# Attention followed by a quantised feed-forward network on one core: product with V in two halves, key and query parts earlier, maxima 26 heads ahead

## The chip, the core and the metric

The kernel runs on one core of one Trainium2 chip. The metric is the device time in microseconds (us) of one execution of the whole program. Engines are named PE (TensorE), DVE (VectorE), ACT (ScalarE), POOL (GpSimd) and SP (SyncE, which here only issues DMAs); each works through its own list of instructions in order, and they meet only through semaphores.

## What is computed

```python
def _L0_xattn_ref(Q, K, V):
    # D_MODEL = 256, N_HEADS = 16, D_K = 16
    q = Q.reshape(B, S, N_HEADS, D_K).transpose(0, 2, 1, 3)   # k and v alike
    scores = jnp.einsum('bhqd,bhkd->bhqk', q, k) / sqrt(D_K)
    attn = jax.nn.softmax(scores, axis=-1)
    out = jnp.einsum('bhqk,bhkd->bhqd', attn, v)
    return out.transpose(0, 2, 1, 3).reshape(B, S, D_MODEL)

x = x + _L0_xattn_ref(_layernorm(x, axis=-1), ctx_1024, ctx_1024)
x = x + _L0_ffn_ref(_layernorm(x, axis=-1), w_gate, w_up, w_down)
```

There are 16 batch items of 256 rows and 256 columns, in float32. `_L0_ffn_ref` quantises its input, its hidden values and its three weights blockwise to FP4 and computes silu(gate) * up, then the down projection, with 704 hidden columns.

## The kernel before

The attention runs first, one step per batch item, then the feed-forward part in tiles of 128 rows. A step of the attention has 16 places, written (g, j) with g and j from 0 to 3; head h = 4g + j. Every engine walks through the same 16 places and does at each what its own `attention_step` lists there. Steps are numbered by the item whose scores they compute; steps -3 to -1 only prepare. Steps 0 to 12 still prepare an item (LEAD = 3 items ahead), steps 13 to 15 do not. Step 15 also turns the weights of the feed-forward part into its operands.

At each place PE does the following.

- `scores` (L1005): two matmuls of the scores of head h into one of three banks SC. It waits until ACT has done the exponential of the head three before.
- `max_scores` (L1019): two matmuls of the scores of a head that lies AHEAD = 22 places further on, into one of two banks MX. DVE takes the row maxima of it (`maximum`, L678, tile MF), and the second next `max_scores` waits for that. With 22, the heads of the next item end at place (2,1), and those of the item after it begin at (2,2), for which the DMAs of its stacks KS and QS must have landed.

ACT takes the exponential of each head (`exp`, L531, tile P). Other work hangs on single places:

- `keys` 0, 1, 2 and `queries` 0, 1, 2 on PE (L944 transposes, L951 subtracts): the float32 keys and queries of an item are split into three bf16 parts in the banks TA and TB. Between them ACT copies each part out (`part_out`, L522, tiles KP and QP): `keys` 1 waits for part 0 to be out, `keys` 2 for part 1. SP then stacks the parts by twelve DMAs into KS and QS.
- `values` (L1037): the product of one group of four heads with V, tile PV. It is eight matmuls, for k = 0 and k = 1 (the two halves of the keys) four of 32 columns each, which lie side by side in the array. float32 takes two passes, so the trace has 16 records in four waves of four. `values` waits for the exponentials of its group of four heads; its first group also waits until PV has been copied out (`evacuate`, L540, tile OT).
- `outputs` 0 and 1 on PE (L988), `denominators` and `output` on DVE (L728, L734): the product is transposed back and divided by its sum.
- `maxima_high`, `maxima_low`, `maxima_out` on DVE (L708, L713, L721) and `maxima` on PE (L976): the row maxima are turned into two more rows of QS, by a DMA, for the scores of the next step.
- `weight_maxima` (L756), `weight_limits`, `weight_inverses` and `round_weights` on DVE, an Abs on ACT (L560) and four operations on POOL quantise a slice of the weights in each step. POOL also copies the keys (L404, KN) and adds the output to x.

The order on each engine is written out by hand. These are the four lines of PE on which the order of `values` rests:

```python
for n, at in enumerate(((0, 3), (1, 1), (1, 3))):      # places of keys 0, 1, 2
for n, at in enumerate(((1, 3), (2, 3), (3, 2))):      # places of queries 0, 1, 2
if (g, j) == ((0, 2), (1, 1), (2, 2), (3, 3))[g]:
    values(st, g)
```

Of the kernel before, what the change touches and what calls it, by code (L numbers as in the profile page):

```python
# [13 lines left out]
H, DK = 16, 16  # L14
QT = S // 128
# [5 lines left out]
HG = 4  # L21
# [12 lines left out]
ROWS = PROD + 2  # L34
RING = 4
IDENTS, CONSTS = 4, 9
AHEAD = 22
LEAD = 3
SCALE, GRID = 1, 0

# [51 lines left out]
def program(nc, x, ctx_in, wg_in, wu_in, wd_in, out):  # L92
# [6 lines left out]
    with es:  # L99
# [25 lines left out]
        KP = [sb(f"KP{r}", [128, 3, 512], bf16) for r in range(2)]  # L125
# [20 lines left out]
        VA = [sb(f"VA{r}", [128, QT, H, 32]) for r in range(2)]  # L146
        P = [sb(f"P{r}", [128, HG, QT, S]) for r in range(2)]
# [24 lines left out]
        PV = pb("PV", [128, 2, S])  # L172
# [4 lines left out]
        TA, TB = T[:, 0, :], T[:, 1, :]  # L177
# [337 lines left out]
        def _(act):  # L515
            def part_out(parts, bank, n, tr, out_sem, st):

                rs = st.slot(LEAD - 2, RING)
                act.wait_ge(tr, st.times(LEAD, 3, n + 1))
                if n == 0 and st.first + LEAD >= 2:  # L520
                    act.wait_ge(stacked[rs], st.turn(LEAD - 2, RING, 192))
                nc.scalar.activation(parts[:, n, :], bank, ACT.Copy).then_inc(out_sem, 1)  # L522
# [24 lines left out]
            def attention_step(st):  # L547
                if st.first == -LEAD:
                    first_step(st)
                    return  # L550
                for g in range(NG):
                    for j in range(HG):
                        exp(st, g, j)
                        for n, at in enumerate(((0, 3), (1, 1), (1, 2))):
                            if (g, j) == at and st.has(LEAD):
                                part_out(KP[st.slot(LEAD, 2)], TA, n, k_tr, k_out, st)
                        if (g, j) == (0, 3) and st.has(GRID):
                            act.wait_ge(w_scaled, st.times(GRID, 1, 1))
                            act.wait_ge(w_grid, st.times(GRID, 2))
                            nc.scalar.activation(WC[:, :], wslice(st, GRID), ACT.Abs, scale=MAGIC).then_inc(w_abs, 1)  # L560
                        if (g, j) == (0, 2) and st.has(-1):
                            evacuate(st, -1, 1)
                        for n, at in enumerate(((2, 1), (2, 3), (3, 3))):
                            if (g, j) == at and st.has(LEAD):
                                part_out(QP[st.slot(LEAD, 2)], TB, n, q_tr, q_out, st)
                        if (g, j) == (3, 1) and st.has(0):
                            evacuate(st, 0, 0)
                        if st.first == B - 1 and HG * g + j < LOTS:
                            weights_out(HG * g + j)
# [96 lines left out]
        def _(dve):  # L666
# [92 lines left out]
            def weight_limits(st):  # L759
                limits(wmax[:, :], wscale[st.slot(SCALE, 2)][:, :], winv[:, :], w_seq, 4, 1, st, SCALE)  # L760
# [14 lines left out]
            def attention_step(st):  # L775
                for g in range(NG):
                    for j in range(HG):
                        maximum(st, g, j)
                        if (g, j) == (0, 1) and st.has(LEAD):
                            statistics(st)  # L780
                        if (g, j) == (0, 1) and st.has(LEAD):
                            aggregate(st)
                        if (g, j) == (1, 1) and st.has(SCALE):
                            weight_maxima(st)
                        if (g, j) == (2, 3) and st.has(SCALE):
                            weight_limits(st)
                        if (g, j) == (3, 1) and st.has(SCALE):
                            weight_inverses(st)
                        if (g, j) == (1, 0) and st.has(LEAD):
                            normalise(st, 0)  # L790
                        if (g, j) == (1, 0) and st.has(LEAD):
                            normalise(st, 1)
                        if (g, j) == (2, 2) and st.has(1):
                            maxima_high(st)
                            maxima_low(st)
                        if (g, j) == (2, 3) and st.has(1):
                            maxima_out(st)
                        if (g, j) == (2, 1) and st.has(-1):
                            denominators(st, 0)
                            output(st, 0)  # L800
                        if (g, j) == (3, 2) and st.has(-1):
                            denominators(st, 1)
                            output(st, 1)
                        if (g, j) == (1, 3) and st.has(GRID):
                            round_weights(st)
                        if st.first == B - 1 and HG * g + j < LOTS:
                            weights_out(HG * g + j)
# [130 lines left out]
        def _(pe):  # L938
# [32 lines left out]
            def maxima(st):  # L971
                pe.wait_ge(m_parts, st.times(1, 1, 1))
                pe.wait_ge(k_out, st.times(LEAD, 3, 3) if st.has(LEAD) else 3 * B)
                pe.wait_ge(o_norm, st.times(-1, 2, 1))
                for q in range(QT):
                    last = nc.tensor.transpose(TA16[0:2 * H, q * 128:(q + 1) * 128],  # L976
                                               MP[st.slot(1, 2)][:, q, :, :].rearrange("p a h -> p (a h)"), identb[:, :])
                last.then_inc(m_tr, 1)

            def outputs(st, q):  # L980
                pe.wait_ge(pv_out, st.times(-1, 2, 2))

                pe.wait_ge(k_out, st.times(LEAD, 3, 3) if st.has(LEAD) else 3 * B)
                pe.wait_ge(o_norm, st.times(-1, 2, q))
                if q == 1 and st.has(1):
                    pe.wait_ge(mt_ready, st.times(1, 1, 1))
                for g in range(NG):
                    last = nc.tensor.transpose(TA[:, g * 128:(g + 1) * 128],  # L988
                                               OT[st.slot(-1, 2)][:, g, q * 128:(q + 1) * 128], ident[:, :])
                last.then_inc(o_tr, 1)  # L990
# [29 lines left out]
                                            KS[r][0:PROD, h, :], start=True, stop=True)  # L1020
                last.then_inc(mx_ready, 1)

            def values(st, g):


                off, g = (0, g - 1) if g else (-1, NG - 1)
                if not st.has(off):
                    return
                r = st.slot(off, 2)
                pe.wait_ge(exp_done, st.times(off, H, HG * (g + 1)))  # L1030
                if g == 0:
                    pe.wait_ge(v_ready, st.times(off, 1, 1))
                if g % 2 == 0:
                    pe.wait_ge(pv_out, st.times(off, 2, g // 2))
                for k in range(QT):
                    for j in range(HG):
                        last = nc.tensor.matmul(PV[32 * j:32 * (j + 1), g % 2, :], VA[r][:, k, HG * g + j, :],  # L1037
                                                P[g % 2][:, j, k, :], start=(k == 0), stop=(k == QT - 1))
                last.then_inc(pv_done, 1)

            def transpose_weights(n):

# [15 lines left out]
            def attention_step(st):  # L1058
                if st.first == -LEAD:
                    first_step(st)  # L1060
                    return
                for g in range(NG):
                    for j in range(HG):
                        scores(st, g, j)
                        max_scores(st, g, j)
                        for n, at in enumerate(((0, 3), (1, 1), (1, 3))):
                            if (g, j) == at and st.has(LEAD):
                                keys(st, n)
                        for n, at in enumerate(((1, 3), (2, 3), (3, 2))):
                            if (g, j) == at and st.has(LEAD):  # L1070
                                queries(st, n)
                        if (g, j) == (2, 3) and st.has(1):
                            maxima(st)
                        if (g, j) == (2, 1) and st.has(-1):
                            outputs(st, 0)
                        if (g, j) == (3, 1) and st.has(-1):
                            outputs(st, 1)
                        if st.first == B - 1 and HG * g + j < LOTS:
                            transpose_weights(HG * g + j)
                        if (g, j) == ((0, 2), (1, 1), (2, 2), (3, 3))[g]:  # L1080
                            values(st, g)

            def term(dst, x, w, chunks, first=False, last=False):

# [150 lines left out]
```

## Time and profile before

| | us |
|---|---|
| median of 3 runs | 541.95 |
| the three runs | 541.03, 541.95, 543.9 |
| the profiled execution | 541.95 |
| span of its profile, first to last instruction | 540.2 |
| of it up to the first scores of item 0 | 40.3 |
| steps 1 to 12, first scores of item 1 to first scores of item 13 | 181.1 |
| steps 13, 14, 15 | 14.28, 13.25, 16.82 |

The profile gives for each engine its busy time, and for single instructions start and length. A record on DVE or ACT is longer than the distance to the next one, as the end of one overlaps the start of the next, so what an instruction costs is read from start to start. Idle time of an engine is shown in brackets behind a row, with the engine that ended it. Some matmul records are missing in the trace: of the L951 matmuls 37 of 64 are there, while the weight load of every one is.

### The profile page before, as it was taken

The numbers are of one execution on the slowest core, as the hardware profiler recorded it, in microseconds if no ns is written. First come the engines' busy times: TensorE is split into PE (matmuls) and PEld (weight loads), VectorE is DVE, ScalarE is ACT, GpSimd is POOL, SyncE is SP. The second block draws the span as 40 slices with busy tenths as digits, with TensorE's granted clock in tenths as the row PEclk, the third lists the DMA queues.
The fourth block names the chain that finished last, engine by engine and source line by source line (L and its number), as shares of the span: only waits on it lengthen the run. The fifth ranks groups of instructions, "written<-read, shape, count | busy, mean of one in ns | idle before, by whom it ended". The sixth has DMA issues, their size and how long they took to land.

```text
span 540.2 us, 13895 instructions
## 1 busy us (share of the span) xinstructions
PE 494.7 (92%) x4105; PEld 396.8 (73%) x4132; DVE 453.2 (84%) x1175; ACT 361.0 (67%) x707; POOL 269.9 (50%) x391
## 2 busy tenths in 40 slices
PE   3759999999999999999886799999999999999996
PEld 2326666666666666665454699999999999999996
DVE  3668999999999999989655788888998888898764
ACT  3227888888888888887683356666556666656653
POOL 5203444554444544433415466676666666666543
PEclk9999999999999999999995999999999999999999
DMA  6795545454455544440000000000000000000000
GB/s 197 195 222 146 143 137 148 121 156 131 134 149 156 142 131 138 118 118 2 4 1 0 2 12 21 21 19 16 13 19 19 19 19 19 10 19 20 21 21 30
DMA packets 43799, 40.63 MB, mean 75 GB/s; under 512 B 4728, under 2 KB 43512, under 8 KB 43768
## 3 DMA queue, kind: packets, MB, share of 16 engines
q1 hardware_dynamic: 43768, 40.26, 26.6%
q8 instruction: 15, 0.25, 0.2%
q14 instruction: 16, 0.13, 0.1%
HBM read 10.55 MB, written 4.19 MB: 27 GB/s over the span
## 4 chain that ended last, share of the span: by engine, by line
PE 57%; DVE 21%; issue 11%; SPq 3%; POOL 2%; DMA 2%; ACT 2%; DVEq 1%; POOLq 0%; ACTq 0%
PE SC L1086 21%; PE PV L1086 12%; DVE MF L678 12%; PE PV L1037 4%; PE SC L1005 4%; PE T L1111 4%; PE MX L1019 4%; PE T L1116 2%; DVE stats L686 2%; DVE QN L699 2%; PE T L988 1%; PE SC L1111 1%; DMA QS<-QP 1%; SPq L291 1%; DVE MP L708 1%
## 5 line engine op out<-in xcount | busy, mean ns | idle before, releaser
L678 DVE TENSOR_REDUCE MF<-MX 128x2 f32<-128x512 f32 x256 | 167.4, 684 | 18.3 <-PE MX L1019 17.7
L531 ACT ACTIVATE P<-SC 128x512 f32<-128x512 f32 x256 | 142.6, 605 | 25.3 <-PE SC L1005 24.4
L1019 PE MATMUL MX<-KS,QS 96*128 96x256 bf16 x512 | 103.8, 287 | 10.2 <-DMA QS<-QP 5.4
L1005 PE MATMUL SC<-QS,KS 98*128 98x256 bf16 x512 | 99.6, 277 | 0.2 <-DMA QS<-MT 0.2
L480 POOL TENSOR_TENSOR HQ<-HN,hscale 128x704 f32<-128x704 f32 x31 | 43.1, 1391 | 60.7 <-DVE HN L835 60.7
L1037 PE MATMUL PV<-P,VA 128*32 128x256 f32 x1024 | 69.4, 389 | 2.7 <-ACT OT L540 0.8
L1019 PEld LDWEIGHTS MX<-KS,QS 96*128 96x128 bf16 x512 | 47.0, 100 | 32.5 <-DVE MF L678 18.6
L610 ACT ACTIVATE HH<-T 128x768 fp32r<-128x768 f32 x31 | 25.2, 813 | 67.0 <-PE T L1111 67.0
L1005 PEld LDWEIGHTS SC<-QS,KS 98*128 98x128 bf16 x512 | 43.7, 98 | 33.7 <-ACT P L531 13.6
L1086 PE MATMUL SC<-WH,XH 128*128 128x352 f32 x256 | 68.1, 348 | 0.0
L1086 PE MATMUL SC<-WH,XL 128*128 128x352 f32 x256 | 62.5, 326 | 0.0
L1086 PE MATMUL SC<-WL,XH 128*128 128x352 f32 x256 | 62.3, 325 | 0.0
L1037 PEld LDWEIGHTS PV<-P,VA 128*32 128x32 f32 x1024 | 27.1, 110 | 26.2 <-issue 8.2
L1086 PEld LDWEIGHTS SC<-WL,XH 128*128 128x128 f32 x256 | 45.3, 191 | 0.0
L1086 PEld LDWEIGHTS SC<-WH,XL 128*128 128x128 f32 x256 | 45.1, 190 | 0.1
L467 POOL TENSOR_TENSOR HN<-HN,hinv 128x704 f32<-128x704 f32 x31 | 43.1, 1391 | 1.0 <-DVE hinv L925 0.9
L432 POOL TENSOR_TENSOR W<-W,WC 128x288 f32<-128x288 f32 (+1 forms) x16 | 12.7, 796 | 59.1 <-DVE WC L767 59.1
L1086 PEld LDWEIGHTS SC<-WH,XH 128*128 128x128 f32 x256 | 41.0, 193 | 1.6
L815 DVE TENSOR_TENSOR HN<-SC,SG 128x352 f32<-128x352 f32 x64 | 33.3, 520 | 10.4 <-PE SC L1086 9.4
L522 ACT ACTIVATE KP<-T 128x512 bf16<-128x512 f32 x48 | 29.0, 603 | 18.2 <-PE T L944 9.5
L579 ACT ACTIVATE SG<-SC 128x352 f32<-128x352 f32 x64 | 29.4, 460 | 16.2 <-PE SC L1086 11.7
L522 ACT ACTIVATE QP<-T 128x512 bf16<-128x512 f32 x48 | 29.6, 616 | 13.8 <-PE T L951 13.1
(134 smaller groups left out, 1018.8 us busy)
## 6 DMA issues: line engine op xcount, KB each, us to landing
KS<-KP SPq DMA_DIRECT2D x96, 128.0 KB, 2.4
QS<-QP SPq DMA_DIRECT2D x96, 128.0 KB, 2.4
X<-in_x SPq DMA_DIRECT2D x16, 256.0 KB, 2.8
C<-in_ctx SPq DMA_DIRECT2D x16, 256.0 KB, 3.1
out<-OB SPq DMA_DIRECT2D x32, 128.0 KB, 1.7
W<-in_L_ffn_w_down SPq DMA_DIRECT2D x1, 704.0 KB, 6.2
W<-in_L_ffn_w_gate SPq DMA_DIRECT2D x1, 640.0 KB, 4.5
W<-in_L_ffn_w_up SPq DMA_DIRECT2D x1, 640.0 KB, 4.9
```

The costliest lines, as they stand in the source:

```text
L467: nc.gpsimd.tensor_tensor(blocks(HN[r][:, :]), blocks(HN[r][:, :]), each(hinv[r][:, :]), ALU.mult).then_inc(hm_ready, 1)
L480: nc.gpsimd.tensor_tensor(blocks(HQ[r][:, 0:FI]), blocks(HN[r][:, :]), each(hscale[r][:, :]), ALU.mult).then_inc(hq_ready, 1)
L522: nc.scalar.activation(parts[:, n, :], bank, ACT.Copy).then_inc(out_sem, 1)
L531: nc.scalar.activation(P[g % 2][:, j, :, :], SC[h % 3][:, :, :], ACT.Exp, scale=0.25).then_inc(exp_done, 1)
L579: nc.scalar.activation(SG[a][:, :], G, ACT.Silu).then_inc(silu_done, 1)
L678: nc.vector.tensor_reduce(MF[st.slot(off, 2)][:, :, h:h + 1], MX[h % 2][:, :, :], AX.X, ALU.max, negate=True).then_inc(mx_done, 1)
L815: nc.vector.tensor_tensor(HN[st.slot(0, 2)][:, a * FH:(a + 1) * FH], U, SG[a][:, :], ALU.mult).then_inc(h_done, 1)
L1005: last = nc.tensor.matmul(SC[h % 3][:, k, :], KS[r][0:ROWS, h, k * 128:(k + 1) * 128], QS[r][0:ROWS, h, :], start=True, stop=True)
L1019: last = nc.tensor.matmul(MX[h % 2][:, q, :], QS[r][0:PROD, h, q * 128:(q + 1) * 128], KS[r][0:PROD, h, :], start=True, stop=True)
L1037: last = nc.tensor.matmul(PV[32 * j:32 * (j + 1), g % 2, :], VA[r][:, k, HG * g + j, :], P[g % 2][:, j, k, :], start=(k == 0), stop=(k == ...
L1086: mm = nc.tensor.matmul(dst, x[:, c, :], w[:, c, :], start=(first and i == 0), stop=(last and i == len(chunks) - 1))
L1111: return nc.tensor.matmul(dst, src, ident[:, :], start=first, stop=False, is_transpose=True, skip_group_check=True)
```

## The change

It touches only the attention part, and no instruction's shape.

- AHEAD goes from 22 to 26, so that at place (1,1) the heads of the next item end, and at (1,2) those of the item after it begin.
- `values` is called twice per group: at (g,1) the four matmuls (eight records) of k = 0, at (g,3) those of k = 1. Before it was called once, at (0,2), (1,1), (2,2), (3,3).
- PE does `keys` 0, 1, 2 at (0,0), (0,3), (1,1) in place of (0,3), (1,1), (1,3), and `queries` at (1,2), (2,1), (3,0) in place of (1,3), (2,3), (3,2). `maxima` goes from (2,3) to (2,0) and `outputs` 0 from (2,1) to (2,2), behind `maxima` instead of ahead of it; its waits are changed to match.
- ACT copies the key parts out at (0,1), (1,0), (1,2) in place of (0,3), (1,1), (1,2), the query parts at (1,3), (2,2), (3,1) in place of (2,1), (2,3), (3,3). Abs goes from (0,3) to (0,0), the two `evacuate` from (0,2) and (3,1) to (0,3) and (2,3).
- DVE does `weight_limits` at (1,2), `weight_inverses` at (2,3), the maxima's steps at (1,2) and (2,0), and the first `output` at (2,3).

```diff
-AHEAD = 22
+AHEAD = 26
...
-                for k in range(QT):
-                    for j in range(HG):
-                        last = nc.tensor.matmul(PV[32 * j:32 * (j + 1), g % 2, :], VA[r][:, k, HG * g + j, :],
-                                                P[g % 2][:, j, k, :], start=(k == 0), stop=(k == QT - 1))
-                last.then_inc(pv_done, 1)
+                for j in range(HG):
+                    last = nc.tensor.matmul(PV[32 * j:32 * (j + 1), g % 2, :], VA[r][:, k, HG * g + j, :],
+                                            P[g % 2][:, j, k, :], start=(k == 0), stop=(k == QT - 1))
+                if k == QT - 1:
+                    last.then_inc(pv_done, 1)
...
-                        if (g, j) == ((0, 2), (1, 1), (2, 2), (3, 3))[g]:
-                            values(st, g)
+                        if j == 1:
+                            values(st, g, 0)
+                        if j == 3:
+                            values(st, g, 1)
```

On PE, in the steady loop, place (1,1) reads before, from its `max_scores` to the scores of (1,2) (SC is `scores`, MX is `max_scores`, T<-KP is `keys` 1 or 2, PV is `values`):

```order
L1019 MATMUL MX<-KS,QS 128x256 [waits mx_done]
L1019 MATMUL MX<-KS,QS 128x256
L959 ISA
L951 MATMUL T<-KP,negidentb 128x512 [waits k_out]
L1030 REGISTER_ALU
L1032 ISA [waits exp_done]
L1034 REGISTER_ALU [waits v_ready]
L1037 MATMUL PV<-P,VA 32x256 [waits pv_out]
L1037 MATMUL PV<-P,VA 32x256 x7
L1005 MATMUL SC<-QS,KS 128x256 [waits exp_done]
```

`keys` 1 and one whole `values` stand here. In the changed kernel the same place reads:

```order
L1019 MATMUL MX<-KS,QS 128x256 [waits mx_done]
L1019 MATMUL MX<-KS,QS 128x256
L959 REGISTER_ALU
L951 MATMUL T<-KP,negidentb 128x512 [waits k_out]
L1031 REGISTER_ALU
L1033 ISA [waits exp_done]
L1035 REGISTER_ALU [waits v_ready]
L1037 MATMUL PV<-P,VA 32x256 [waits pv_out]
L1037 MATMUL PV<-P,VA 32x256 x3
L1005 MATMUL SC<-QS,KS 128x256 [waits exp_done]
```

The matmul of L951 here is now `keys` 2, which needs key part 1 where `keys` 1 needed part 0, and behind it stands half a `values`.

On ACT, from the exponential of (0,2) up to that of (1,0), which is the next row, the order before is this (P is `exp`, OT is `evacuate`, KP is `part_out`, WC is Abs):

```order
L531 ACTIVATE P<-SC 128x512 [waits sc_ready]
L537 REGISTER_ALU
L540 ACTIVATE OT<-PV 128x512 [waits pv_done]
L528 REGISTER_ALU
L531 ACTIVATE P<-SC 128x512 [waits sc_ready]
L519 REGISTER_ALU
L522 ACTIVATE KP<-T 128x512 [waits stacked3,k_tr]
L558 REGISTER_ALU
L559 REGISTER_ALU [waits w_scaled]
L560 ISA [waits w_grid]
L560 ACTIVATE WC<-W 128x288
L528 REGISTER_ALU
```

In the changed kernel, from the exponential of (0,3) to that of (1,1), it is this:

```order
L531 ACTIVATE P<-SC 128x512 [waits sc_ready]
L537 REGISTER_ALU
L540 ACTIVATE OT<-PV 128x512 [waits pv_done]
L528 REGISTER_ALU
L531 ACTIVATE P<-SC 128x512 [waits pv_done,sc_ready]
L519 REGISTER_ALU
L522 ACTIVATE KP<-T 128x512 [waits k_tr]
L528 REGISTER_ALU
L531 ACTIVATE P<-SC 128x512 [waits sc_ready]
```

The copy of PV now stands behind the exponential of (0,3), and key part 1 is copied out right behind the exponential of (1,0), not behind that of (1,1).

## Rows read from the trace of the kernel before

**Rows 1.** The page: busy time per engine, and the chain that ended last.

```profile
PE 494.7 (92%) x4105; PEld 396.8 (73%) x4132; DVE 453.2 (84%) x1175; ACT 361.0 (67%) x707; POOL 269.9 (50%) x391
PE 57%; DVE 21%; issue 11%; SPq 3%; POOL 2%; DMA 2%; ACT 2%; DVEq 1%; POOLq 0%; ACTq 0%
```

**Rows 2.** Busy time by stage: stretch, length, PE, PEld, DVE, ACT, POOL, clock, DMA.

```profile
56.01:237.11 181.10, 172.43 (x1781) 115.16 (x1801) 173.36 (x408) 152.98 (x301) 83.70 (x131) 1.00 0.49 138
...
237.11:251.39 14.28, 13.43 (x143) 8.01 (x139) 12.50 (x29) 9.92 (x20) 4.74 (x8) 1.00 0.21 57
251.39:264.64 13.25, 12.38 (x131) 6.94 (x127) 10.85 (x29) 9.89 (x19) 4.66 (x8) 1.00 0.01 3
```

**Rows 3.** PE in order of time, one `values` of a steady step: start, length.

```profile
155.45 0.38 PE L1005 MATMUL SC<-QS,KS 98*128 98x256 bf16 x2
155.67 0.38 PE L1019 MATMUL MX<-KS,QS 96*128 96x256 bf16 x2
155.99 1.07 PE L1037 MATMUL PV<-P,VA 128*32 128x256 f32 x16
156.99 0.39 PE L1005 MATMUL SC<-QS,KS 98*128 98x256 bf16 x2
...
158.01 0.28 PE L976 MATMUL T<-identb,MP 128*32 128x128 bf16 x2 [0.41 <-DVE MP L713]
158.23 0.39 PE L1005 MATMUL SC<-QS,KS 98*128 98x256 bf16 x2
```

**Rows 4.** PE in order of time, from the last wave of one `values` into the next step.

```profile
161.42 0.40 PE L1037 MATMUL PV<-P,VA 128*32 128x256 f32 x4
161.75 0.39 PE L1005 MATMUL SC<-QS,KS 98*128 98x256 bf16 x2
...
162.64 0.38 PE L1005 MATMUL SC<-QS,KS 98*128 98x256 bf16 x2
163.15 0.39 PE L1019 MATMUL MX<-KS,QS 96*128 96x256 bf16 x2
```

**Rows 5.** ACT in order of time, the stretch around `evacuate`.

```profile
163.23 0.60 ACT L531 ACTIVATE P<-SC 128x512 f32<-128x512 f32 x1
164.61 0.60 ACT L540 ACTIVATE OT<-PV 128x512 f32<-128x512 f32 x1 [0.78 <-PE PV L1037]
165.11 0.59 ACT L531 ACTIVATE P<-SC 128x512 f32<-128x512 f32 x1
165.58 0.60 ACT L522 ACTIVATE KP<-T 128x512 bf16<-128x512 f32 x1
```

**Rows 6.** PE in order of time, the same stretch.

```profile
163.47 1.07 PE L1037 MATMUL PV<-P,VA 128*32 128x256 f32 x16
164.48 0.39 PE L1005 MATMUL SC<-QS,KS 98*128 98x256 bf16 x2
...
166.09 0.39 PE L1019 MATMUL MX<-KS,QS 96*128 96x256 bf16 x2
```

**Rows 7.** ACT, the exponential of (1,2), whose scores began at 152.59.

```profile
153.02 0.60 ACT L531 ACTIVATE P<-SC 128x512 f32<-128x512 f32 x1
```

**Rows 8.** PE, the scores to which it belongs.

```profile
152.59 0.39 PE L1005 MATMUL SC<-QS,KS 98*128 98x256 bf16 x2
```

**Rows 9.** DVE in order of time, end of one step and start of the next.

```profile
160.25 0.64 DVE L678 TENSOR_REDUCE MF<-MX 128x2 f32<-128x512 f32 x1
...
161.16 0.42 DVE L734 TENSOR_TENSOR onrm<-T,rden 128x256 f32<-128x256 f32 x1
161.50 0.68 DVE L678 TENSOR_REDUCE MF<-MX 128x2 f32<-128x512 f32 x1
162.40 1.29 DVE L678 TENSOR_REDUCE MF<-MX 128x2 f32<-128x512 f32 x2 [0.22 <-PE MX L1019]
```

**Rows 10.** PE before the first scores (40.33), where it waits for a stack.

```profile
35.23 1.04 PE L1019 MATMUL MX<-KS,QS 96*128 96x256 bf16 x4 [4.12 <-DMA QS<-QP]
...
40.33 0.60 PE L1005 MATMUL SC<-QS,KS 98*128 98x256 bf16 x2 [0.21 <-DMA QS<-MT]
```

**Rows 11.** SP in order of time, the stack of queries of a steady step.

```profile
161.88 3.80 SPq L291 DMA_DIRECT2D QS<-QP  x6
```

**Rows 12.** The page's DMA issues: count, size of one, us from issue to landing.

```profile
QS<-QP SPq DMA_DIRECT2D x96, 128.0 KB, 2.4
```

More of the change, by code:

```diff
@@ L553, in attention_step @@
                         exp(st, g, j)
[L554 to L557, printed above, removed]
+                        if (g, j) == (0, 0) and st.has(GRID):
                             act.wait_ge(w_scaled, st.times(GRID, 1, 1))
@@ L560, in attention_step @@
                             nc.scalar.activation(WC[:, :], wslice(st, GRID), ACT.Abs, scale=MAGIC).then_inc(w_abs, 1)
-                        if (g, j) == (0, 2) and st.has(-1):
+                        for n, at in enumerate(((0, 1), (1, 0), (1, 2))):
+                            if (g, j) == at and st.has(LEAD):
+                                part_out(KP[st.slot(LEAD, 2)], TA, n, k_tr, k_out, st)
+                        if (g, j) == (0, 3) and st.has(-1):
                             evacuate(st, -1, 1)
-                        for n, at in enumerate(((2, 1), (2, 3), (3, 3))):
+                        for n, at in enumerate(((1, 3), (2, 2), (3, 1))):
                             if (g, j) == at and st.has(LEAD):
                                 part_out(QP[st.slot(LEAD, 2)], TB, n, q_tr, q_out, st)
-                        if (g, j) == (3, 1) and st.has(0):
+                        if (g, j) == (2, 3) and st.has(0):
                             evacuate(st, 0, 0)
@@ L784, in attention_step @@
                             weight_maxima(st)
+                        if (g, j) == (1, 2) and st.has(SCALE):
+                            weight_limits(st)
                         if (g, j) == (2, 3) and st.has(SCALE):
-                            weight_limits(st)
-                        if (g, j) == (3, 1) and st.has(SCALE):
                             weight_inverses(st)
@@ L792, in attention_step @@
                             normalise(st, 1)
-                        if (g, j) == (2, 2) and st.has(1):
+                        if (g, j) == (1, 2) and st.has(1):
                             maxima_high(st)
                             maxima_low(st)
-                        if (g, j) == (2, 3) and st.has(1):
+                        if (g, j) == (2, 0) and st.has(1):
                             maxima_out(st)
-                        if (g, j) == (2, 1) and st.has(-1):
+                        if (g, j) == (2, 3) and st.has(-1):
                             denominators(st, 0)
@@ L973, in maxima @@
                 pe.wait_ge(k_out, st.times(LEAD, 3, 3) if st.has(LEAD) else 3 * B)
-                pe.wait_ge(o_norm, st.times(-1, 2, 1))
+                pe.wait_ge(o_norm, st.times(-1, 2))
                 for q in range(QT):
@@ L984, in outputs @@
                 pe.wait_ge(o_norm, st.times(-1, 2, q))
-                if q == 1 and st.has(1):
+                if q == 0 and st.has(1):
                     pe.wait_ge(mt_ready, st.times(1, 1, 1))
@@ L1021, in max_scores, with values @@
                 last.then_inc(mx_ready, 1)
-            def values(st, g):
+            def values(st, g, k):
                 off, g = (0, g - 1) if g else (-1, NG - 1)
@@ L1029, in values @@
                 r = st.slot(off, 2)
[L1030 to L1034, printed above, removed]
-                for k in range(QT):
-                    for j in range(HG):
-                        last = nc.tensor.matmul(PV[32 * j:32 * (j + 1), g % 2, :], VA[r][:, k, HG * g + j, :],
-                                                P[g % 2][:, j, k, :], start=(k == 0), stop=(k == QT - 1))
-                last.then_inc(pv_done, 1)
+                if k == 0:
+                    pe.wait_ge(exp_done, st.times(off, H, HG * (g + 1)))
+                    if g == 0:
+                        pe.wait_ge(v_ready, st.times(off, 1, 1))
+                    if g % 2 == 0:
+                        pe.wait_ge(pv_out, st.times(off, 2, g // 2))
+                for j in range(HG):
[3 more added lines that the diff above has]
+                    last.then_inc(pv_done, 1)
             def transpose_weights(n):
@@ L1065, in attention_step @@
                         max_scores(st, g, j)
-                        for n, at in enumerate(((0, 3), (1, 1), (1, 3))):
+                        for n, at in enumerate(((0, 0), (0, 3), (1, 1))):
                             if (g, j) == at and st.has(LEAD):
                                 keys(st, n)
-                        for n, at in enumerate(((1, 3), (2, 3), (3, 2))):
+                        for n, at in enumerate(((1, 2), (2, 1), (3, 0))):
                             if (g, j) == at and st.has(LEAD):
                                 queries(st, n)
-                        if (g, j) == (2, 3) and st.has(1):
+                        if (g, j) == (2, 0) and st.has(1):
                             maxima(st)
-                        if (g, j) == (2, 1) and st.has(-1):
+                        if (g, j) == (2, 2) and st.has(-1):
                             outputs(st, 0)
```

## The prediction

> **What bounds the kernel now.** I read the page first: PE is busy 92% of the span and holds 57% of the chain, DVE 84% and 21% [rows 1]. Then the stages. Steps 1 to 12 of the attention take 181.1 us, 15.09 each, and in them PE is busy 172.4 and DVE 173.4 [rows 2]. So two engines are nearly full at once, and a change of the order can gain only what they wait for each other. Third, I read single starts of a steady step (161.75 to 176.79, 15.04 long) to see how much that is. PE goes from `scores` to `max_scores` in 0.22, and from there to the next in 0.22 [rows 3]. It is late in four places: `maxima` waits for DVE, shown as 0.41, of which 0.26 is real, as a missing L951 matmul (0.22 from start to start, taken as the pair's cadence) lies in it [rows 3]; a `max_scores` starts 0.51 after its `scores` instead of 0.22, because DVE still reads the bank after a whole `values` [rows 4]; two more are late by 0.06 (one is at 166.09 [rows 6], 0.28 behind its `scores` at 165.81). That is 0.6 in a step, so PE needs 14.44. DVE waits 0.22 in a step and sometimes on itself [rows 9], so it needs about 14.8.
>
> **Product with V in halves.** From the start of the last `max_scores` to the next `scores` is 1.32, of which 0.22 would be there without `values`: one `values` costs 1.10 [rows 3]. Its four waves come 0.22 apart (1.07 for the group less 0.40 for the last record is 0.67 for three), 0.88 in all. The other 0.22 lies at the ends: PV starts 0.32 after `max_scores`, 0.10 late [rows 3], and `scores` starts 0.33 after the last wave, 0.11 late [rows 4]. Two halves have two waves each and both ends twice: 2 x (0.44 + 0.22) = 1.32, which is 0.22 more; with the third digit of the starts 0.23. Four groups make 0.92 in a step. It lies on PE, which has 0.6 to spare, so at least 0.3 of it is visible whatever else improves. The instructions at the ends are between full-width work and 32-column work; `maxima`, also 32 columns wide, loses time on its way out too (158.01 to 158.23 for two short matmuls [rows 3]).
>
> The Trainium skill, TensorEngine Tiling (Array Packing), Key Properties, says that a change of the tiling mode drains the engine, which makes both ends a price of each visit and gives the sum below. Were the ends a price of the semaphore wait ahead of `values`, which the second half lacks, the sum would be lower; that is the third rival.
>
> **Key parts.** `keys` 2 now stands at (1,1) and needs key part 1, which ACT copies out behind the exponential of (1,0). Count from the start of the scores of (1,0). PE does four steps of 0.22 and is ready for `keys` 2 at 0.88. ACT: the last wave of the half `values` at (0,3) started 0.33 earlier [rows 4]. `evacuate`, which now follows it at once, starts about 0.44 after the last wave (the wave at 163.47 + 0.67 = 164.14 less rounding, the copy at 164.61, so 0.45 to 0.47 [rows 5, 6]), that is at 0.12. The exponential of (1,0) follows 0.50 later, at 0.62, and the copy of key part 1 0.47 after that, at 1.09; it takes 0.60 [rows 5]. With 0.05 for the semaphore `keys` 2 starts at 1.74 and PE has waited 0.86. Without `evacuate` the exponential would start 0.43 after its scores [rows 7, 8] and the wait would be 0.68. The exponential is done before `keys` 2 in both orders; what is new is that only one place lies between `scores` of (1,0) and the need. Before there were two between part 1 and `keys` 2, and PE did not wait. Behind `keys` 2 stand a half `values` and all later scores, so the engine that has the most work stands still. DVE covers none of it: it holds `max_scores` of (1,1) up by 0.17 at most.
>
> **What goes away.** The gap between two `max_scores` around a `values` shrinks from 1.54 to 1.10, less than two maxima of DVE (0.61 each: two take 1.29 and one 0.68 [rows 9]), so the late `max_scores` [rows 4] goes. `maxima` gets a place more and its wait goes too. With PE slower, DVE has slack anyway. `keys` 0 at (0,0) needs the last `output` of DVE, which ends 1.33 after the start of the maximum of (3,2) (160.25 to 161.58 [rows 9]); laid against PE it is late by 0.1. So a steady step is 14.44 + 0.92 + 0.86 + 0.1 = 16.3; adding the instructions one by one gives 16.2. I take 1.2 over 15.09 (0.3 without the key wait), and 12 x 1.2 = 14.4.
>
> **What costs nothing.** The query parts have half a `values` or an `outputs` between exponential and need: slack 0.5 or more. The second `evacuate`, at (2,3), ends 0.8 before its `values`. POOL and Abs are early enough: POOL is busy less than half [rows 2] and the inverse it waits for comes two places sooner. SP's stack of queries starts two places sooner and is needed four places sooner: 3.8 for six issues and 2.4 to land [rows 11, 12] end some 1.5 before `max_scores` of (1,2) in a step of 16.2. If that cover is gone, PE waits at (1,2) for the DMA.
>
> **AHEAD.** Four more heads of maxima come ahead of the first scores. They stand behind the stack that lands at 35.23 [rows 10], and DVE takes 0.61 each there, so the first scores come 2.4 later, less the 0.2 that these wait for a DMA now: +2.2 (bounds 0, if DVE and PE overlap better, and 3.4, if each costs the 0.85 per head of the six between 35.23 and 40.33 [rows 10]). Step 0 has three groups in halves and the key wait without `evacuate`: +0.8. Step 13 has no keys; PE falls to about 13.7 with the halves (14.44 + 0.92 less 1.76 for the two transposes at 0.44 and four subtractions at 0.22), and DVE stops starving: -0.6 of its 14.28 [rows 2]. Step 14 has four heads of maxima less (0.9 on PE, 2.4 on DVE) and then runs at the pace of ACT and PE: about 11.9 for 13.25 [rows 2], -1.3. Step 15 is a chain between PE, ACT and DVE on the weights: +0.3. The feed-forward part does not change.
>
> **The sum.** Against the profiled execution (541.95, span 540.2, 1.75 around it; it is also the median of the runs): 14.4 + 0.8 + 2.2 - 0.6 - 1.3 + 0.3 = +15.8, so 557.7.
>
> **Rivals.** First, the key wait is hidden: DVE's statistics at (0,1) or an earlier start of ACT put PE no further ahead than part 1. For it speaks that PE and DVE were locked together; against it that PE, now the slowest, arrives early. Then a step is 15.4, and the sum is 12 x 0.35 + 0.3 + 2.2 - 0.6 - 1.3 + 0.3 = +5.1: 547. Second, the query stack is late at (1,2), or more than one copy of ACT holds PE: 0.4 or more in each step, 562 and above. Against it speaks the slack of 1.5. Third, the ends of `values` belong to the wait in front of it and not to the change of width: 0.1 in place of 0.92 per step and PE at 15.4 to 15.5 with the key wait, which is the first rival's sum less what the halves cost in steps 13 to 15: about 546. Against it speaks that the end at the way out is there too, where no wait differs. Fourth, on the other side: the halves let DVE run without a stop and PE's added time stays below the 0.6 that it waits now. The point of decision is that 0.6: with 0.1 for the halves and no key wait PE needs 14.6, DVE 14.8 decides, and the step is 0.25 to 0.3 shorter, 12 x -0.27 + 2.2 - 0.6 - 1.3 = -2.9: 539.
>
> **How the numbers follow.** A measurement of this kernel can tell about 0.5% (2.7 us) from no change. Forecast 0.55, first rival 0.20, second 0.07, third 0.08, fourth 0.10. The forecast itself spans 552 to 561 by the bounds of the start (0 to 3.4) and the key wait (0.68 to 0.86). To hold 8 in 10 the range must take in the first rival: 546 to 561. Faster by over 0.5% is most of the fourth (0.08); within 0.5% is the rest of it and the low ends of the first and third (0.10); slower is 0.82.
>
> **What would show it.** Right: steps of about 16.2 between first scores; PV records in groups of eight with `scores` 0.33 behind the second wave and PV 0.32 behind `max_scores`; an idle of about 0.9 ahead of the weight load of L951 at (1,1), released by ACT KP; DVE idle over 1 in a step; first scores near 42.5. Wrong: steps at or below 15.4, PV halves that follow at 0.22 without ends, or `keys` 2 back to back with `max_scores`. My weakest numbers are the key wait, which hangs on where ACT stands after `evacuate`, and the first 45 us.

## The result, and the profile after

| | before | changed |
|---|---|---|
| median of 4 runs, us | 542.92 (541.03 to 544.59) | 561.97 (560.26 to 563.6) |
| span of the profiled execution | 540.2 | 561.5 |
| first scores of item 0 | 40.3 | 44.7 |
| steps 1 to 12 | 181.1 | 198.4 |
| steps 13, 14, 15 | 14.28, 13.25, 16.82 | 14.43, 12.34, 16.91 |

The changed kernel is slower, by a factor of 1.0364 (95% interval 1.033 to 1.0397), 19 us by the medians. The direction was forecast, and the predicted 557.7 is 4.3 short of the 561.97, which lies 1 us above the range (546 to 561).

Busy time per engine and the chain, from the page of the changed kernel, where [rows 1] stood:

```profile
PE 518.8 (92%) x4132; PEld 386.5 (69%) x4132; DVE 453.3 (81%) x1175; ACT 366.8 (65%) x707; POOL 270.7 (48%) x391
PE 81%; issue 5%; ACT 4%; SPq 3%; DVE 2%; POOL 2%; DMA 2%; ACTq 0%; DVEq 0%; POOLq 0%
```

DVE held 21% of the chain before and holds 2% now: PE alone decides. Busy time by stage, with the columns of [rows 2]:

```profile
60.72:259.16 198.44, 192.40 (x1800) 105.63 (x1801) 172.93 (x408) 157.63 (x300) 83.53 (x129) 1.00 0.46 126
```

DVE does the same 173 us of work, now spread over 198. PE is shown busy 20 us longer for the same matmuls; a part of this is only that 19 more of their records are there (1800 for 1781), as on the page (4132 for 4105, with 4132 weight loads in both).

The place (1,0) to (1,2) in one steady step of the changed kernel, PE in order of time:

```profile
163.13 0.64 PE L1037 MATMUL PV<-P,VA 128*32 128x256 f32 x8
163.71 0.39 PE L1005 MATMUL SC<-QS,KS 98*128 98x256 bf16 x2
163.96 0.39 PE L1019 MATMUL MX<-KS,QS 96*128 96x256 bf16 x2
164.19 0.38 PE L1005 MATMUL SC<-QS,KS 98*128 98x256 bf16 x2
164.56 0.39 PE L1019 MATMUL MX<-KS,QS 96*128 96x256 bf16 x2
165.47 0.39 PE L951 MATMUL T<-KP,negidentb 128*128 128x512 bf16 x1 [0.52 <-ACT KP L522]
165.79 0.64 PE L1037 MATMUL PV<-P,VA 128*32 128x256 f32 x8
166.36 0.39 PE L1005 MATMUL SC<-QS,KS 98*128 98x256 bf16 x2
```

Three things are to be seen. `keys` 2 (L951) starts 0.91 behind `max_scores` where 0.22 would do, and ACT ends that idle time with a copy of KP. The `max_scores` at 163.96 and 164.56 are late by 0.03 and 0.15. And the half `values` takes 0.57 from its start to the next scores, for 0.44 of waves. This is where ACT was meanwhile:

```profile
163.84 0.60 ACT L540 ACTIVATE OT<-PV 128x512 f32<-128x512 f32 x1 [0.39 <-PE PV L1037]
164.33 0.59 ACT L531 ACTIVATE P<-SC 128x512 f32<-128x512 f32 x1
164.81 0.60 ACT L522 ACTIVATE KP<-T 128x512 bf16<-128x512 f32 x1
```

ACT waits for the half product, copies PV, takes the exponential of (1,0), and only then copies key part 1. Counted from the scores of (1,0) at 163.71, these start at 0.13, 0.62 and 1.10.

### The profile page after: what moved, and what is told of

Read it like the earlier page. It is cut to its first block, busy times and chain, and to the rows that moved or that the text cites. A ratio compares the mean times of both kernels' runs of the same rounds, so it can differ in the third digit from the quotient of the medians.

```text
span 561.5 us, 13946 instructions
## 1 busy us (share of the span) xinstructions
PE 518.8 (92%) x4132; PEld 386.5 (69%) x4132; DVE 453.3 (81%) x1175; ACT 366.8 (65%) x707; POOL 270.7 (48%) x391
## 4 chain that ended last, share of the span: by engine, by line
PE 81%; issue 5%; ACT 4%; SPq 3%; DVE 2%; POOL 2%; DMA 2%; ACTq 0%; DVEq 0%; POOLq 0%
PE SC L1089 20%; PE PV L1037 12%; PE PV L1089 12%; PE SC L1005 11%; PE MX L1019 9%; PE T L1114 4%; PE T L944 3%; PE T L951 3%; PE T L988 3%; PE T L1119 2%; ACT KP L522 2%; ACT P L531 1%; DMA QS<-QP 1%; SPq L291 1%; PE SC L1114 1%
## 5 line engine op out<-in xcount | busy, mean ns | idle before, releaser
L678 DVE TENSOR_REDUCE MF<-MX 128x2 f32<-128x512 f32 x256 | 170.0, 687 | 37.8 <-PE MX L1019 34.8
L531 ACT ACTIVATE P<-SC 128x512 f32<-128x512 f32 x256 | 148.0, 599 | 45.2 <-PE SC L1005 43.2
L1019 PE MATMUL MX<-KS,QS 96*128 96x256 bf16 x512 | 104.2, 288 | 11.9 <-DMA QS<-QP 8.2
L1037 PE MATMUL PV<-P,VA 128*32 128x256 f32 x1024 | 82.4, 395 | 0.0
L1005 PEld LDWEIGHTS SC<-QS,KS 98*128 98x128 bf16 x512 | 39.1, 98 | 58.6 <-ACT P L531 31.9
L1019 PEld LDWEIGHTS MX<-KS,QS 96*128 96x128 bf16 x512 | 47.8, 101 | 33.5 <-DVE MF L678 17.1
L1037 PEld LDWEIGHTS PV<-P,VA 128*32 128x32 f32 x1024 | 20.4, 108 | 28.9 <-issue 28.3
```

The lines of the kernel that those rows point to most:

```text
L531: nc.scalar.activation(P[g % 2][:, j, :, :], SC[h % 3][:, :, :], ACT.Exp, scale=0.25).then_inc(exp_done, 1)
L678: nc.vector.tensor_reduce(MF[st.slot(off, 2)][:, :, h:h + 1], MX[h % 2][:, :, :], AX.X, ALU.max, negate=True).then_inc(mx_done, 1)
L1005: last = nc.tensor.matmul(SC[h % 3][:, k, :], KS[r][0:ROWS, h, k * 128:(k + 1) * 128], QS[r][0:ROWS, h, :], start=True, stop=True)
L1019: last = nc.tensor.matmul(MX[h % 2][:, q, :], QS[r][0:PROD, h, q * 128:(q + 1) * 128], KS[r][0:PROD, h, :], start=True, stop=True)
```

## The experiments

Every kernel was compared with the kernel before on the same chip, whose median was 543.6, 544.5 and 544.2 in the three groups. "Step" is the mean length of steps 1 to 12, from scores to scores: 15.09 in the kernel before, 16.54 in the changed one.

**Halves joined.** The changed kernel, with this edit:

```diff
-                        if j == 1:
-                            values(st, g, 0)
                         if j == 3:
+                            values(st, g, 0)
                             values(st, g, 1)
```

> The changed kernel with the two halves of the product with V side by side again, at (g,3); all else as changed. In the changed kernel's trace each half starts 0.20 behind the last matmul before it and the scores start 0.31 behind the second wave, so one visit fewer is worth 0.23. Theory (the ends belong to the change between full-width and 32-column matmuls): four visits fewer in a step, steps of 15.5 to 15.7 in place of 16.54, total 561.97 - 16 x 0.92 = about 547. Rival (the halves pay back part of it, since DVE no longer starves between two max_scores): DVE waits come back and the steps stay at 16.0 or above, total 554 or more. The idle ahead of keys 2 at (1,1) should be unchanged in both.

Measured 552.47 us, ratio 1.0152 (1.0128 to 1.0176), step 15.66. The steps are where the theory put them, 0.87 shorter. The total is 5 above it. The theory counted 0.92 for all 16 steps, and the profiled execution gives it in fewer: step 0 is 0.3 longer, steps 13 and 14 are 0.7 shorter each, and step 15 went up, from 16.9 to 18.3. That last one is not the order in the main, but TensorE's clock. From 278.41 to 281.82, inside step 15, it was granted at 0.50, its lower level of 1.2 GHz (1.00 is 2.4 GHz). PE was busy through all of it, so it can have cost up to half of the 3.4 us, an estimate. A whole `values` took 1.93 there, and the next one, at 1.00 again, 1.07:

```profile
279.03 1.93 PE L1037 MATMUL PV<-P,VA 128*32 128x256 f32 x16
...
284.93 1.07 PE L1037 MATMUL PV<-P,VA 128*32 128x256 f32 x16
```

Just before the clock fell, PE had stood idle for 2.01 us in one piece, waiting for DVE. Of the eleven traces, the four with 3.4 to 6.8 us at 0.50 in step 15 take 17.9 to 19.0 for it (this run, and below both edits, queries 0 later and AHEAD alone), and the seven with none take 16.3 to 16.9. The feed-forward part is 1.4 longer too, of which more at the end.

The wait for the key part is still there (`T L951 <- ACT KP` in the list of waits: PE and the weight loads), and PE's waits at `max_scores` grew. From the waits in steps 1 to 12: who waited for whom, us in total, times, longest.

```profile
PEld T L951 <- ACT KP L522: 9.6, 12, 0.9
PEld MX L1019 <- DVE MF L678: 9.5, 28, 0.7
```

In the changed kernel the second of these is 5.1. So a part of what joining saves does come back as waits for DVE, as the rival has it, but the smaller part.

**Key part earlier.** The changed kernel, with ACT copying key part 1 behind the exponential of (0,3) and ahead of `evacuate`:

```diff
-                        for n, at in enumerate(((0, 1), (1, 0), (1, 2))):
+                        for n, at in enumerate(((0, 1), (0, 3), (1, 2))):
```

> The changed kernel with one line of ACT changed: key part 1 is copied out at (0,3), ahead of the copy of PV, in place of behind the exponential of (1,0). Theory (PE stands still at keys 2 because the part comes late): its idle of about 0.6 to 0.7 in each of 13 steps goes, steps 15.9, total about 553 to 554. Rival (PE is held there by DVE or by the exponential anyway, so the wait only moves to the next max_scores or scores): steps above 16.3, total 560 or more.

Measured 554.67 us, ratio 1.0198 (1.0179 to 1.0218), step 15.90: the step as the theory said, the total 0.7 above it. One copy, moved by one place on ACT, is worth 0.64 in a step and 7.3 us by the medians. No wait of L951 for ACT is left in steps 1 to 12, and no other takes its place: those at `max_scores` are 4.9 us where they were 5.1.

**Both.**

> Both of the two edits before. Theory: the two prices add, as both lie on PE, until DVE decides at 14.8: steps of 14.9 to 15.1, as before the change, and what is left is the later start, total 543 to 546. Rival (they overlap, one covers the other): steps of 15.4 or more, total 550 or more.

Measured 548.88 us, ratio 1.0116 (1.0083 to 1.0148), step 15.51. The rival holds for the steps, and the total lies between the two, with step 15 at 18.4 by the lower clock. Of the 0.64 of the key part only 0.15 is left when the halves are joined. The trace names what took its place, PE in order of time at (1,1) and (1,2):

```profile
171.07 0.38 PE L951 MATMUL T<-KP,negidentb 128*128 128x512 bf16 x1
171.29 0.38 PE L1005 MATMUL SC<-QS,KS 98*128 98x256 bf16 x2
171.51 0.38 PE L1019 MATMUL MX<-KS,QS 96*128 96x256 bf16 x2
172.27 0.55 PE L944 MATMUL T<-ident,QN 128*128 128x128 f32 x3 [0.38 <-DVE QN L699]
```

`keys` 2 now follows at once, but `queries` 0, also moved a place sooner by the change, waits 0.5 for the normalised queries of DVE. In the changed kernel, and in the one with the key part alone earlier, no wait at `queries` 0 is in the list: there half a `values` stands in front of it at (1,1), so PE comes later.

**Queries 0 later, on top of both.**

```diff
-                        for n, at in enumerate(((1, 2), (2, 1), (3, 0))):
+                        for n, at in enumerate(((1, 3), (2, 1), (3, 0))):
```

> The changed kernel with the two halves joined at (g,3), key part 1 out at (0,3) ahead of the copy of PV, and also queries 0 back from (1,2) to (1,3). In the run without this last edit PE waited 0.5 in a step at queries 0 for the normalised queries of DVE, and the steps were 15.5. Theory: this was the next wait behind the two found; without it steps of 15.0 to 15.2, total 543 to 546, the rest being the start. Rival (DVE is late for all of PE there, the wait only goes to max_scores of (1,3)): steps stay at 15.4 or above.

Measured 553.37 us, ratio 1.0173 (1.012 to 1.0226), step 15.83: the theory is wrong and the rival right, and the step even grew by 0.3. PE no longer waits at `queries` 0, but at `max_scores`, from the waits in steps 1 to 12:

```profile
PEld MX L1019 <- DVE MF L678: 21.3, 41, 1.0
PE MX L1019 <- DVE MF L678: 8.2, 12, 0.8
```

DVE has statistics, two normalisations and the maxima of the weights between (0,1) and (1,1), and PE, which is let past `queries` 0, meets it at the next bank. The two traces also show why the step grew. PE in order of time from (1,1) to (1,3), and DVE beside it:

```profile
174.63 0.38 PE L951 MATMUL T<-KP,negidentb 128*128 128x512 bf16 x1
...
175.29 0.38 PE L1005 MATMUL SC<-QS,KS 98*128 98x256 bf16 x2
176.42 0.39 PE L1019 MATMUL MX<-KS,QS 96*128 96x256 bf16 x2 [0.75 <-DVE MF L678]
176.65 0.60 PE L944 MATMUL T<-ident,QN 128*128 128x128 f32 x4
177.18 1.07 PE L1037 MATMUL PV<-P,VA 128*32 128x256 f32 x16
...
174.86 0.91 DVE L699 TENSOR_SCALAR QN<-X,mv,rstd 128x256 f32 x2
175.68 0.69 DVE L678 TENSOR_REDUCE MF<-MX 128x2 f32<-128x512 f32 x1
```

With `queries` 0 at (1,2), PE waits until the two QN are done and then transposes them while DVE takes the next maximum. With `queries` 0 at (1,3), PE waits for the QN and for that maximum as well, and has the transposes still before it. From `keys` 2 to the whole `values` it takes 2.55 here and 2.23 before (171.07 to 173.30), which is the 0.32 of the step. So the early `queries` 0 filled a wait for DVE with work.

**Halves in the kernel before.** This pays for the second visit and adds none of the new waits:

```diff
                         scores(st, g, j)
+                        if (g, j) == ((0, 2), (1, 1), (2, 2), (3, 3))[g]:
+                            values(st, g, 0)
                         max_scores(st, g, j)
...
                         if (g, j) == ((0, 2), (1, 1), (2, 2), (3, 3))[g]:
-                            values(st, g)
+                            values(st, g, 1)
```

> The kernel before with each product with V in two halves around the max_scores of the same place (first half between scores and max_scores, second half behind them, where the whole stood); nothing else moves. So the price of a visit is paid twice with none of the new waits of the changed kernel. Theory: 0.9 more of PE in a step, of which at most the present waits for DVE (0.3 a step, at the max_scores behind or ahead of values) are paid back; steps of 15.7 to 16.0 in place of 15.09, total 551 to 555. Rival (the visits are cheap and what slowed the changed kernel is its waits and its start): steps at or below 15.3, total 546 or less. First scores near 40.3 and the stack landed near 35.2, as both stand ahead of any product.

Measured 547.11 us, ratio 1.0051 (1.0029 to 1.0073), step 15.41. Both had the size wrong; the prediction's own floor for PE, 14.44 + 0.92 = 15.36, has it nearly right. The ends are as large as around a whole product, also at the second half, which has no wait in front of it. PE in order of time:

```profile
164.69 0.40 PE L1037 MATMUL PV<-P,VA 128*32 128x256 f32 x4
165.02 0.39 PE L1019 MATMUL MX<-KS,QS 96*128 96x256 bf16 x2
165.34 0.64 PE L1037 MATMUL PV<-P,VA 128*32 128x256 f32 x8
165.91 0.39 PE L1005 MATMUL SC<-QS,KS 98*128 98x256 bf16 x2
```

0.33 from the second wave of the first half to `max_scores`, 0.32 from there to the second half, as in [rows 3, 4]. PE spends 0.9 more in a step and gives up most of the 0.6 that it waited: the late `max_scores` of (0,2) is gone, and PE's wait at `maxima` is 0.6 us in steps 1 to 12 where it was 5.4 (`PE T L976 <- DVE MP`). So 0.32 is left to be seen.

**One product in halves.** The same, for (3,3) alone:

```diff
-                        if (g, j) == ((0, 2), (1, 1), (2, 2), (3, 3))[g]:
+                        if (g, j) == (3, 3):
                             values(st, g, 0)
                         max_scores(st, g, j)
```

> The kernel before with only the product with V at (3,3) in two halves around max_scores; the other three whole. DVE stood idle 0.22 a step behind the whole one there, and PE then waited 0.29 at max_scores of (0,2). Theory (a second visit costs 0.22 of PE and is paid back where it ends a wait of both engines): PE needs 14.7, DVE 14.8; steps of 14.85 to 15.0, total 540 to 543 beside 542 to 544 for the kernel before. Rival (the wait moves to another max_scores): steps of 15.05 to 15.2, no change in total.

Measured 547.01 us, ratio 1.0063 (1.004 to 1.0086), step 15.33. Neither was right: this is slower by 0.6%, and one product in halves costs 0.24 in a step, all that its ends take. Its trace shows why nothing came back. PE:

```profile
162.51 0.39 PE L1005 MATMUL SC<-QS,KS 98*128 98x256 bf16 x2
162.74 0.38 PE L1019 MATMUL MX<-KS,QS 96*128 96x256 bf16 x2
162.96 0.38 PE L1005 MATMUL SC<-QS,KS 98*128 98x256 bf16 x2
163.18 0.38 PE L1019 MATMUL MX<-KS,QS 96*128 96x256 bf16 x2
163.40 0.38 PE L1005 MATMUL SC<-QS,KS 98*128 98x256 bf16 x2
163.91 0.39 PE L1019 MATMUL MX<-KS,QS 96*128 96x256 bf16 x2
```

and DVE:

```profile
163.16 1.29 DVE L678 TENSOR_REDUCE MF<-MX 128x2 f32<-128x512 f32 x2 [0.42 <-PE MX L1019]
```

DVE now stands idle 0.42 where it was 0.22 in [rows 9], as PE comes to (0,0) later, and the `max_scores` of (0,2) at 163.91 is as late as in [rows 4]. All four cost little more than this one: there the late `max_scores` is gone.

**AHEAD alone.** The kernel before with `AHEAD = 26`.

> The kernel before with AHEAD = 26 and nothing else. Theory: the first scores come later by four maxima of DVE, 2.4, so near 42.8, and the stack that PE waits for lands at 35.2 as before; step 14 gives back about 1; total 543 to 545. Rival (the start of the changed kernel, 4.3 later, is AHEAD's alone, with 1.9 of it from a stack that lands later): first scores near 44.7, total 545 to 547.

Measured 550.19 us, ratio 1.0125 (1.0108 to 1.0142), step 15.25, first scores at 45.5. More than either expected. With the keys at their old places, a `max_scores` that waits for the first stack stands ahead of them on PE, and SP starts the second stack of keys at 19.63 where it was 16.95; later, the first scores wait for the rows of maxima too:

```profile
45.53 0.61 PE L1005 MATMUL SC<-QS,KS 98*128 98x256 bf16 x2 [0.57 <-DMA QS<-MT]
```

So this run does not isolate the start of the changed kernel, where the keys are moved with it. The lower clock is in the total too: 3.4 us of it lie in step 15, which takes 17.9. Two of its steps wait for a stack (`PE MX L1019 <- DMA QS<-QP`, 1.2 us) and take 15.95 and 15.76; the other ten take 15.13 in the mean, so a larger AHEAD gains nothing by itself in a steady step.

**AHEAD = 23.** The kernel before, with `maxima_high` and `maxima_low` a place sooner:

```diff
-AHEAD = 22
+AHEAD = 23
...
-                        if (g, j) == (2, 2) and st.has(1):
+                        if (g, j) == (2, 1) and st.has(1):
                             maxima_high(st)
                             maxima_low(st)
```

> The kernel before with AHEAD = 23 and maxima_high and maxima_low of DVE one place sooner, at (2,1), ahead of the first output; nothing else. PE's wait for them at (2,3), 0.26 to 0.4 a step, should go. Theory: DVE, which needs 14.8, then decides; steps of 14.8 to 14.95, 12 x 0.2 gained, against 0.6 later first scores: total 540 to 543. Rival (PE and DVE wait for each other in turn, the time comes back at the next max_scores): steps of 15.05 or more, total 543 to 545.

Measured 544.81 us, ratio 1.0006 (0.9982 to 1.0029), step 15.19. The rival, though its steps are 0.1 longer than before: the wait of `maxima` for DVE is gone from the list, and the waits at `max_scores` are 11.3 us in steps 1 to 12 where they were 7.1:

```profile
PEld MX L1019 <- DVE MF L678: 11.3, 43, 0.4
```

**The changed kernel again**, for its start.

> The changed kernel once more, for the start alone. In eight traces the first max_scores behind the second stack came between 34.5 and 37.1, in the changed kernel at 37.1. Theory (this is the spread of the DMAs from one execution to the next, and AHEAD costs only the four maxima behind it): the distance from there to the first scores is 7.5 to 7.6 again, whatever the landing is. Rival (the changed kernel's own start delays the stack): 37.0 or later again.

One run, 565.2 us, step 16.54. The distance from the first `max_scores` behind the second stack to the first scores is 7.57, as in the first trace of this kernel, and that `max_scores` is at 37.33. So the rival holds for the landing. The theory holds for what follows it, but not "whatever the landing is", as the two landings are nearly the same; the traces with the same start and other landings are below.

No version beat the kernel before.

## Why the prediction was right and where it was not

The two spans differ by 21.4. Against the terms of the sum, each read from the two traces:

| term | predicted | measured |
|---|---|---|
| steps 1 to 12 | +14.4 | +17.34 |
| step 0 | +0.8 | +0.4 |
| first scores later | +2.2 | +4.34 |
| step 13 | -0.6 | +0.15 |
| step 14 | -1.3 | -0.9 |
| step 15 and all behind it | +0.3 | +0.1 |
| sum | +15.8 | +21.4 |

**What bounds the kernel.** Right: both engines were at their limit, and PE's floor of 14.44 plus the halves is what the kernel before with halves takes (15.41). The 0.6 of waits could not be had by moving single pieces: each of three tries (AHEAD = 26 and AHEAD = 23 in the kernel before, one product in halves) moved them or lost more.

**Product with V in halves.** Right, mechanism and size: 0.23 a visit predicted, 0.22 to 0.24 measured, and it does not depend on a wait in front of it, which ends the third rival. That it is the width and not the type of the numbers is to be read in the kernel before: `outputs` is float32 too, but full width, and stands between the same bf16 matmuls at their usual distances, 0.22 in front and 0.44 for its four transposes with nothing behind:

```profile
230.16 0.38 PE L1019 MATMUL MX<-KS,QS 96*128 96x256 bf16 x2
230.38 0.60 PE L988 MATMUL T<-ident,OT 128*128 128x128 f32 x4
230.82 0.38 PE L1005 MATMUL SC<-QS,KS 98*128 98x256 bf16 x2
```

and `maxima`, bf16 but 32 columns wide, does lose time [rows 3]. The Trainium skill (TensorEngine Tiling (Array Packing), Key Properties) says that a change of tiling mode drains the engine. The trace agrees: each visit is 0.10 late on its way in and 0.11 on its way out.

**Key parts.** Right, nearly to the digit: predicted starts 0.12, 0.62 and 1.09 for the three steps of ACT and 1.74 for `keys` 2, measured 0.13, 0.62, 1.10 and 1.76. The delay of `max_scores` by DVE, put at 0.17, was 0.18 in the step shown; it lies inside the 0.86. Moving the copy took the wait away, which ends the first rival. It gave back 0.64, about what 0.86 leaves without DVE's 0.18, which stayed.

**The steady step: the term that was mis-sized.** I put it at 16.3; it is 16.54, 0.25 in each of twelve steps and 3 us in all, of the 5.6 by which the spans miss the sum. Without these 3 us the time would lie inside the range. For the remaining waits I had written 0.1, for `keys` 0 behind the last `output`; the sum left out two others of the same size. `keys` 0 stands 0.30 behind its `max_scores` where 0.22 would do, about 0.1 late. So does `outputs` 1, which waits for the output before it:

```profile
160.06 0.38 PE L1019 MATMUL MX<-KS,QS 96*128 96x256 bf16 x2
160.36 0.63 PE L944 MATMUL T<-ident,KN 128*128 128x128 f32 x4
...
173.33 0.38 PE L1019 MATMUL MX<-KS,QS 96*128 96x256 bf16 x2
173.63 0.63 PE L988 MATMUL T<-ident,OT 128*128 128x128 f32 x4
```

And the scores of (0,0) wait for the exponential of (3,3): head 15 and head 0 both use the first of three banks, so at this one place `scores` depends on the head just before, not on the head three before, as I had described it. It was hidden as long as a whole product stood at (3,3). PE of the changed kernel:

```profile
159.17 0.64 PE L1037 MATMUL PV<-P,VA 128*32 128x256 f32 x8
159.84 0.38 PE L1005 MATMUL SC<-QS,KS 98*128 98x256 bf16 x2
```

0.67 instead of the usual 0.57; the two exponentials behind which it starts are these, of ACT:

```profile
158.61 1.09 ACT L531 ACTIVATE P<-SC 128x512 f32<-128x512 f32 x2 [0.47 <-PE SC L1005]
```

They end at 159.70. With the three waits at 0.1 each the sum of the prediction gives 16.5. This is read from the rows; no run took one of them away alone.

**The range.** The prediction says that its forecast spans 552 to 561 by the bounds of the start and the key wait. These bounds do not give that: upwards the start adds 1.2 and the key wait nothing, as 0.86 is already in the sum, which ends at 558.9; downwards it is about 553. The steady step itself, the largest term, had no bound upwards.

**The start: the other term that was too small.** Four more maxima ahead of the first scores: 5.10 from the landing to the scores before, 7.57 after, so +2.47 where 2.4 was worked out, less the 0.2 I took off. The 7.57 is no constant: in the run with both edits it is 6.80. There PE worked for 3.4 us, from 37.9 on, at its full pace of 0.22 from one pair of matmuls to the next. In the kernel before and in the changed one it works at half of it at the start, 0.43 from pair to pair with records of 0.63, until 45.7 and 48.3. In the changed kernel:

```profile
47.66 0.63 PE L1019 MATMUL MX<-KS,QS 96*128 96x256 bf16 x2
...
48.43 0.38 PE L1019 MATMUL MX<-KS,QS 96*128 96x256 bf16 x2
```

That is the pace of the lower clock, 1.2 GHz: in the run with both edits the same pairs take 0.63 in 41.4 to 44.7, where the granted clock is 0.50. Before 48.3 the profile of the changed kernel has no record of the clock, so that its 1.00 there says nothing.

Missed is that the stack itself landed 1.9 later (37.1 for 35.2; 37.3 in the other execution of the same kernel). Some of that is the spread of the DMAs: over the kernels with the start of the changed one the landing was at 34.5, 34.9, 36.5, 36.8, 37.1 and 37.3, over those with the start of before at 34.6, 35.2, 35.2 and 35.9, with first issues of that stack between 24.9 and 25.8. Whether the changed start also has a part of its own stays open. My upper bound for the start, 3.4, left the landing out.

**Step 0.** Its +0.4 in place of +0.8 is in part chance. At half pace PE was for 5.4 us of this step in the kernel before, for 3.6 in the changed kernel, and for 5.7 in the other execution of the changed kernel, where step 0 takes 16.48, which is +0.8.

**Steps 13 and 14.** Too hopeful by 0.75 and 0.4. With the halves joined these steps take 13.76 and 11.64, so it is the second visits that keep them long.

**What costs nothing.** Right: in steps 1 to 12 PE does not wait for a stack in the changed kernel, nor for POOL.

The fourth rival, the only one that was faster, would have needed less than 0.6 of added PE time in a step; the visits alone take 0.9.

## What to carry to other kernels

Where two engines are both nearly full and hand small buffers to each other, cutting a long piece in two is not free smoothing: price each cut by the ends seen around the whole piece, and compare it with all the waits that it could end. When a step is moved forward, count its chain in time from the row before it to the row that needs it, also where a ring of buffers wraps around, since a piece that looked like mere work may have been the cover of such a wait. Ends of waits don't add up: two of them at the same place hid a third here.

## What was not expected of the hardware

The same DMAs at the start, issued within 1.0 us of each other in ten traces, landed over a span of 2.8 us (34.5 to 37.3). What decides the landing stays open.

The feed-forward part behind, which no kernel here touched, took between 246.2 and 248.6 us, and this goes with the clock granted to TensorE. Between the attention and this part PE has little to do (before: 281.5 to 293.6, busy 6.2 of 12.1 us), the clock falls to 0.50, and it comes back to 1.00 only inside the feed-forward part. In the three traces with 246.2 or 246.3 the clock was at 0.50 for 5.6 us of the feed-forward part, in the three with 246.8 to 247.2 for 6.7 to 7.2, and in the four with 248.2 to 248.6 for 8.2 to 9.4. The trace of the kernel before, with 246.5 and 4.6, is a little out of line. This is read side by side; no run set the clock.

Landing and clock together are as large as the differences between runs of one kernel, and larger than most of the single edits. So an edit in the steady step is better judged by the length of the steady steps, where the clock was 1.00 in every trace here, than by the total of one execution.
